# Depthwise convolution: its band matrices spread to DRAM ahead of time, and its results stored in longer runs

**Profile.** How to read it: one execution, slowest core, us unless ns; L and a number is a source line. 1 busy time by engine, 2 the same in 40 slices (tenths; PEclk the granted TensorE clock), 3 DMA queues, 4 the chain that set the end, 5 groups by cost and what they waited for, 6 DMA issues and landing times. The chain is left out here.

```text
span 3843.5 us, 47806 instructions
## 1 busy us (share of the span) xinstructions
PE 3307.7 (86%) x11093; PEld 1438.0 (37%) x11093; DVE 3110.5 (81%) x4521; ACT 2219.0 (58%) x3542; POOL 3045.7 (79%) x1670
## 2 busy tenths in 40 slices
PE   6999999998998998999999899899984579977776
PEld 1333333333333333333333333333331243446665
DVE  3888999999999999999999999999995412229995
ACT  4555666665566555566666556655551408856676
POOL 3998999999999999999999999999993000039995
PEclk8999999999999999999999999999997789989998
DMA  4666677777677676667777767666676782330001
GB/s 141 206 200 212 210 216 217 218 218 226 209 221 218 215 224 200 209 212 217 216 219 219 225 209 221 219 214 216 202 220 144 178 200 68 86 102 2 2 26 42
DMA packets 246228, 693.61 MB, mean 180 GB/s; under 512 B 120598, under 2 KB 121688, under 8 KB 194424
## 3 DMA queue, kind: packets, MB, share of 16 engines
q1 hardware_dynamic: 219864, 684.82, 59.1%
q10 hardware_dynamic: 26112, 6.30, 0.7%
HBM read 648.73 MB, written 42.29 MB: 180 GB/s over the span
## 5 line engine op out<-in xcount | busy, mean ns | idle before, releaser
L905 POOL TENSOR_TENSOR m_c_sb<-m_hs,m_c_sb 128x1024 f32<-128x1024 f32 x768 | 1794.0, 2352 | 118.3 <-DVE m_hs L808 73.7
L492 PE MATMUL m_y_ps<-m_c_sb,m_ident 128*128 128x512 f32 x3072 | 1572.7, 619 | 0.0
L808 DVE TENSOR_TENSOR_SCAN m_hs<-m_da,m_carry,m_b_ps 128x512 f32<-128x512 f32 x896 | 1112.3, 1264 | 0.0
L492 PEld LDWEIGHTS m_y_ps<-m_c_sb,m_ident 128*128 128x128 f32 x3072 | 591.3, 198 | 709.7 <-issue 630.2
L808 DVE TENSOR_TENSOR_SCAN m_hs<-m_b_ps,m_carry,m_inflow 128x512 f32<-128x512 f32 x640 | 808.3, 1263 | 0.0
L874 POOL TENSOR_TENSOR m_inflow<-m_du,m_inflow 128x1024 f32<-128x1024 f32 x320 | 753.7, 2355 | 20.3 <-DMA m_inflow<-bc_rows 18.9
L677 ACT ACTIVATE m_b_ps<-m_delta,m_scan_w 128x512 f32<-128x512 f32 x640 | 437.3, 686 | 573.3 <-DVE m_hs L808 573.3
L793 DVE TENSOR_TENSOR m_b_ps<-m_du,m_b_ps 128x512 f32<-128x512 f32 x896 | 608.6, 679 | 150.2 <-PE m_b_ps L506 145.4
L677 ACT ACTIVATE m_da<-m_delta,m_scan_w 128x512 f32<-128x512 f32 x896 | 619.2, 708 | 1.4 <-DVE m_delta L740 0.2
L1888 POOL TENSOR_SCALAR t_hn<-t_tok,t_mv,t_r 128x96 f32<-128x96 f32 x256 | 181.3, 718 | 518.7 <-ACT t_r L1720 518.6
L506 PE MATMUL m_b_ps<-m_b_parts,m_sel 96*128 96x512 bf16 x896 | 354.0, 396 | 188.8 <-DVE m_hs L808 181.7
(11 more groups left out here) (179 smaller groups left out, 3985.3 us busy)
## 6 DMA issues: line engine op xcount, KB each, us to landing
m_c_sb<-bc_rows SPq DMA_DIRECT2D x256, 1024.0 KB, 4.7
m_c_sb<-bc_rows SPq DMA_DIRECT2D x256, 512.0 KB, 6.3
m_inflow<-bc_rows SPq DMA_DIRECT2D x192, 512.0 KB, 5.7
m_inflow<-bc_rows SPq DMA_DIRECT2D x256, 256.0 KB, 7.2
seq<-m_xr SPq DMA_DIRECT2D x32, 384.0 KB, 8.4
c_band<-band_dram SPq DMA_DIRECT2D x96, 112.0 KB, 3.7
m_xa<-in_x SPq DMA_DIRECT2D x16, 384.0 KB, 6.3
m_xr<-in_x SPq DMA_DIRECT2D x16, 384.0 KB, 5.5
```

Source lines behind the costliest of these rows:

```text
L492: last = mm(y_ps[:], ident[:], c_sb[:, QUAD * (q % C_RING) + slot, :], start=False, stop=(s == QUADS_T - 1 and slot == QUAD - 1))
L808: nc.vector.tensor_tensor_scan(hs[:, u % RING, :], factor, inflow_of, carry[:, u:u + 1], ALU.mult, ALU.add).then_inc(h_ready, 1)
L905: nc.gpsimd.tensor_tensor(c_sb[:, slot + i:slot + i + 2, :], hs[:, u % RING:u % RING + 2, :], c_sb[:, slot + i:slot + i + 2, :], ALU.mult) ...
```

**Old kernel.**

| what | value |
|---|---|
| median of 3 runs | 3828.71 us (3825.76 to 3829.42) |
| profiled execution, its own time | 3845.27 us |
| span of that profile | 3843.5 us |
| TensorE busy over the span | 86% |
| VectorE, GpSimd busy over the span | 81%, 79% |
| band loads | 96 of 112 KB, 3.7 us to landing |
| row loads of the convolution | 48 of 128 KB, 3.4 us to landing |
| stores of the convolution | 96 of 64 KB, 3.3 us to landing |
| loads of the result by the MLP | 16 of 384 KB, 5.1 us to landing |

**Computes.**

```python
# layer 1: 7x7 depthwise convolution, then LayerNorm over channels and an MLP, and the residual
h = conv_general_dilated(x, conv_w, (1, 1), padding=((3, 3), (3, 3)),
                         dimension_numbers=('NCHW', 'OIHW', 'NCHW'), feature_group_count=96)
h = h + conv_b[None, :, None, None]
h = transpose(h, (0, 2, 3, 1))
h = (h - h.mean(-1)) * rsqrt(h.var(-1) + 1e-5) * ln_g + ln_b
h = gelu(h @ w1 + b1) @ w2 + b2
return transpose(h, (0, 3, 1, 2)) * layer_scale + x
```

**Change tried.** In the scan stage, ahead of each of the four pairs of a layer and two images, 24 copies from DRAM to DRAM on SyncE's queue write the full bands of 24 channels; the convolution then loads one pair of bands with one transfer, 128 runs of 1792 B. The result tensor in DRAM is laid out as channel, row, image, column, so that ScalarE's queue stores a step with two transfers, in runs of 1 KB, instead of four in runs of 256 B; the MLP's loads of it now read runs of 256 B instead of 4 KB.

```diff
+            def spread_bands(turn):
+
+                if turn == 0:
+                    sp.wait_ge(line_stored, BEGUN + 16)
+                for c in range(turn * BANDS_TURN, (turn + 1) * BANDS_TURN):
+                    line = bass.AP(line_dram.tensor, c * KSIZE * BAND, [(1, HEIGHT), (BAND, KSIZE), (1, HEIGHT)])
+                    sp.dma_start(band_dram[c].rearrange("y (d k) -> y d k", k=HEIGHT), line).then_inc(bands_stored, 16)
+
             before = None
             for l in range(LAYERS):
                 for pair in range(PAIRS):
                     base = (l * PAIRS + pair) * CHUNKS
+                    spread_bands(l * PAIRS + pair)
                     step(base, l, pair, 0, (l, pair, 2), before, False)
...
+            sp.wait_ge(bands_stored, BEGUN + 16 * CH)
...
+BANDS_TURN = CH // (LAYERS * PAIRS)
...
             def load_band(p):
-                for c2 in range(2):
-                    lo = c2 * HEIGHT
-                    line = bass.AP(band_dram.tensor, (2 * p + c2) * KSIZE * BAND,
-                                   [(1, HEIGHT), (BAND, KSIZE), (1, HEIGHT)])
-                    sp.dma_start(band[lo:lo + HEIGHT, p % T_RING, :, :], line).then_inc(band_in[p % T_RING], 16)
+                sp.dma_start(band[:, p % T_RING, :, :].rearrange("p d k -> p (d k)"),
+                             band_dram[2 * p:2 * p + 2].rearrange("c y n -> (c y) n")).then_inc(band_in[p % T_RING], 16)
...
-                sp.dma_start(cb[i % LOADS], conv_dram[b, :, k * GT:(k + 1) * GT].rearrange("c (j n) -> c j n", n=N)
+                sp.dma_start(straight(cb[i % LOADS]), conv_dram[:, k * GROWS:(k + 1) * GROWS, b, :]
                              ).then_inc(cb_in[i % LOADS], 16)
...
-                for i in range(2):
-                    for h in range(2):
-                        act.dma_start(conv_dram[:, 4 * q + 2 * h + i, :].rearrange("b (y w) -> y b w", w=WIDTH),
-                                      rows[h * HEIGHT:(h + 1) * HEIGHT, 2 * q + i, :, :]).then_inc(S["conv_stored"], 16)
+                for h in range(2):
+                    act.dma_start(conv_dram[4 * q + 2 * h:4 * q + 2 * h + 2].rearrange("c y b w -> y c (b w)"),
+                                  rows[h * HEIGHT:(h + 1) * HEIGHT, 2 * q:2 * q + 2, :, :].rearrange("y c b w -> y c (b w)")
+                                  ).then_inc(S["conv_stored"], 16)
...
-    conv_dram = nc.dram_tensor("conv_dram", (BATCH, CH, TOK), fp32, kind="Internal").ap()
-    band_dram = nc.dram_tensor("band_dram", (CH, KSIZE * BAND), fp32, kind="Internal").ap()
+    conv_dram = nc.dram_tensor("conv_dram", (CH, HEIGHT, BATCH, WIDTH), fp32, kind="Internal").ap()
+    line_dram = nc.dram_tensor("line_dram", (CH, KSIZE * BAND), fp32, kind="Internal").ap()
+    band_dram = nc.dram_tensor("band_dram", (CH, HEIGHT, KSIZE * HEIGHT), fp32, kind="Internal").ap()
```

More of the change, by code:

```diff
@@ L144, in part_consts, with mamba_stage @@
     return {"head_mask": head_mask, "ident": ident, "sel": sel, "sel2": sel2.reshape(SPLIT, -1), "keep": keep}
-def mamba_stage(nc, take, g, seq, bc_rows, conv_weights, band_dram):
+def mamba_stage(nc, take, g, seq, bc_rows, conv_weights, line_dram, band_dram):
     ctx = ExitStack()
@@ L222, in mamba_stage @@
          skip_ready, y_gated, proj_ready, out_added,
-         conv_weights_in, line_zero, line_ready, line_stored) = [sem("m_" + n) for n in (
+         conv_weights_in, line_zero, line_ready, line_stored, bands_stored) = [sem("m_" + n) for n in (
              "consts_in sel_in front_w_in taps_in scan_w_in fills_done sel_ready a_exp a_ready x_in xr_in stored "
@@ L231, in mamba_stage @@
              "skip_ready y_gated proj_ready out_added "
-             "conv_weights_in line_zero line_ready line_stored").split()]
+             "conv_weights_in line_zero line_ready line_stored bands_stored").split()]
         STEPS_L = STEPS // LAYERS
@@ L352, in _ @@
             sp.wait_ge(line_ready, BEGUN + 1)
-            sp.dma_start(band_dram, tap_line.rearrange("c d k -> c (d k)")).then_inc(line_stored, 16)
+            sp.dma_start(line_dram, tap_line.rearrange("c d k -> c (d k)")).then_inc(line_stored, 16)
             store_bc(0)
@@ L1123, in _ @@
                     load_band(2 * q + T_RING + 1)
-            sp.wait_ge(S["conv_stored"], BEGUN + 16 * CH)
+            sp.wait_ge(S["conv_stored"], BEGUN + 32 * DOUBLES)
             for i in range(LOADS):
@@ L1167, in convolve @@
                 for p in (2 * q, 2 * q + 1):
-                    pe.wait_ge(band_in[p % T_RING], BEGUN + 32 * (p // T_RING + 1))
+                    pe.wait_ge(band_in[p % T_RING], BEGUN + 16 * (p // T_RING + 1))
                 if q < 2:
@@ L1962, in build @@
         conv_weights = ConvWeights(nc, held, g)
-        stage(mamba_stage, seq, bc_rows, conv_weights, band_dram)
+        stage(mamba_stage, seq, bc_rows, conv_weights, line_dram, band_dram)
         stage(fuse_conv_stage, conv_weights, seq[LAYERS - 1], x1_dram, conv_dram, band_dram, conv_out)
```

**Forecast.** The prediction took the DMA engines to bound the convolution. Gains of 22 us there, 2 before it and 2 less about 1 at its end sum to 25, against 5 for bursts: 3809 us, 3796 to 3829 for 8 times in 10.

**After the run.** The edit hardly moved the run time (-0.48%).

The kernel with the change takes 3813.09 us (median of 9 runs, 3794.85 to 3821.82) against 3827.47 us before (median of 9 runs, 3825.76 to 3843.27): a ratio of 0.9952, with a 95% interval of 0.9931 to 0.9973. It is faster, by half a per cent. Timed twice more beside the kernel before, it gave 0.9932 (0.9907 to 0.9957) and 0.9886 (0.9850 to 0.9921); all 20 of its runs together have a median of 3804.4 us, all 64 of the kernel before 3832.9 us.

A forecast was written before the change was run, and what follows sets the result against it.

The forecast's parts named there:

- The convolution is bound by the engines of the DMA, and will fall from 104 to 82 us: Convolution: DMA engines, 94% busy, are the limit; longer runs move data faster, so 82 us, 22 us shorter.
- the prediction's sum: Convolution, DMA engine time after the change: bands 30 us, stores 23, unchanged row loads 25, together 78 us.
- Stores in runs of 1 KB give 8 of the 22 us of engine time that the change saves: Convolution: result stores (6.3 MB) at 270 GB/s need 23 us of engine time instead of 31.
- the end of the convolution: Last eight store issues, 5.26 us, become four: saves 2 us, loses about 1 on result reads of 256 B.
- The eight bands loaded ahead give 2 us: Busy stretch before the convolution: the eight bands loaded ahead give about 2 us.
- The bursts cost 5 us: Scan stage: four bursts of 24 copies, each about 16 us of issue, delay loads behind them; 5 us charged for all.
- The way to a slower kernel: Scan stage: 256 B copies at half rate stall the scan about 12 us, four times, ending at 3850 us; slower 0.12.
- The sum, 25 us less: Convolution, the stretch before it and its end together: 25 us less, before 5 us charged for the bursts.

The follow-up runs named there:

- the second trace after: The changed kernel as it is, run and traced again beside the kernel before: 3804.76 us, ratio 0.9932 (0.9907 to 0.9957).

**Why the prediction came out right, and what it missed.**

The main cause of the gain is the new way of loading the bands, in half as many transfers and in longer runs. With the old stores put back, and the copies and band loads kept, the kernel took 3804.18 us, where in the same comparison the whole change took 3804.76 and the kernel before 3837.68; its convolution took 81.2 us, against 104.3 before and 79.7 to 82.2 with the whole change. With the new stores alone the convolution took 104.4.

- *The convolution is bound by the engines of the DMA, and will fall from 104 to 82 us.* The size is right (81.3 us, the mean of three traces), the reason only half of it. Two limits lay close together. One is the engines' time, their busy share of the stretch: 0.91 x 104.3 = 95 us before and 0.94 x 79.7 = 75 after, where the prediction's sum had 78. The other is SyncE's queue, which issued 24 loads for every four steps without a gap, in 17.4 to 18.2 us, where TensorE needs 11.8. The step that failed is "the limit is the DMA engines": when only the stores were changed the engines had 6 us less to do and the convolution not one less; with long runs but the old number of band loads it still took 97.2 us with the engines busy 0.79 of the time, and with half as many loads in the old short runs 94.0 us with the engines full at 0.97. The prediction counted the bytes and left out that the change also halves the band issues.
- *Stores in runs of 1 KB give 8 of the 22 us of engine time that the change saves.* They freed 6 us (95 to 89), which alone bought nothing inside the convolution. In the end of the convolution they bought 2.1 us by themselves, 1.8 to 2.4 with the rest of the change, against 1 predicted; with the new band loads and the old stores that end took 13.0 us, where the whole change took 8.9 to 9.5.
- *The eight bands loaded ahead give 2 us.* This term was mis-sized: the fusing product, the 1x1 product ahead of the convolution, took 37.5 to 39.6 us in the traces with the old loads and 30.4 to 31.2 with the new loads and stores, 6 to 9 us less (33.8 in the one trace with the new loads and the old stores). Its last two inputs stand behind the band loads in SyncE's queue; 16 issues took 47.05 us before, 8 took 31.96 after, with the engines full in both stretches (1.04 and 1.01 by the profile's count). In the trace of before the product waited 5.88 us for these inputs, and lost 3.5 us more behind the wait: the last 16 matmuls took 10.57 us at a mean granted clock of 0.67, where in the second trace after, behind a wait of 0.87 us, they took 7.11 at 1.00.
- *The bursts cost 5 us.* They cost none that can be seen: with the copies alone the ratio was 1.0006 (0.9988 to 1.0024). The burst's 17.4 us of issue was sized well (16), and GpSimd does stall, 6.4 us after the second one, but the scan's step stays at 88.75 us through it: GpSimd is busy 82.2 us of it, so the stall just fits. The way to a slower kernel was copies at half the rate that stall the scan by 12 us each time. A rate near that came, 24 copies of 112 KB in 17.4 us, 158 GB/s, though what the trace shows full in that time is the issuing queue; the stall of the scan did not come.
- *The sum, 25 us less.* Behind the scan the traces show 31 to 40 us less. With the 5 us for the bursts taken off, the prediction had 20. The first comparison gave only 14.4 us by medians, the two later ones 33 and 35. That the first median, 3813.09 us, lies within 4 us of the 3809 predicted is luck: the gain of the stages was some 11 to 20 us larger than predicted, and slow steps in the scan, which the prediction did not know of, can move an execution by 10 to 20 us the other way.

The Trainium skill says in "DMA: Bandwidth & Descriptors", section "Why small descriptors are slow (HBM only)", that a descriptor of 256 B pays a fixed overhead of 27%; the traces agree in direction, since with the bands in long runs and the stores as before the engines' time in the convolution fell from 95 to 80 us (0.98 x 81.2). The same page of the Trainium skill says in "Issuing engines are not separate DMA queues" that the time to initiate a DMA is usually small relative to the DMA itself; in this convolution it was not, at 0.67 to 0.75 us for each of the 112 KB loads (10.78 and 12.06 us for 16), where 112 KB at the 205 to 207 GB/s of the kernel before are some 0.56 us.

What stays open is the scan. Its steps, of 88.75 us, at times run at up to 92.25 us, three to six in a row, at the start or behind the change of layer; such traces stand 17 to 29 us above 88.75 us a step in sum, the others 5 to 8. In a slow step the same 200 matmuls keep TensorE busy 85.0 instead of 81.0 us, at a mean granted clock of 0.93 instead of 0.96, while the other engines are no busier. What sets such a run of steps off is not shown. It was in all four traces of kernels without the copies and in one of six with them. Whether the copies keep it away, and so give a part of the gain, was not settled: with the copies alone no gain was measured, while the changed kernel was 15 us faster than the same kernel without them. That these steps make up the spread of the timed runs, which have no traces, is likely and not shown: of 55 further executions of the kernel before, the six with a mean granted clock of 0.937 took 3822 to 3828 us, the three with 0.927 or 0.928 took 3859 to 3867, but such a mean does not say where in the span the clock was lost.

**What to carry to other kernels.**

When the engines of the DMA look full, look at the issuing queue's own timeline as well: transfers one behind the other with no gap and no wait can be a second limit, and are one where the engines are not full beside them (0.79 busy here, in 97.2 us). The cure for one limit alone was worth a third to a half of both (7 and 10 of 22 to 25 us). Fewer and larger transfers in longer runs cured both, and the work moved for that into an earlier stage cost nothing that could be measured: the stall that it brought (6.4 us) fitted into the time that the stalled engine had to spare there. Where executions of one kernel differ by 20 us, compare two traces stage by stage and not their spans, and set the granted clock of the stages side by side.

**What the runs showed of the hardware that we had not expected.**

A load's issue is not a constant. These are the issues of the band loads (min/median/max in ns): of the kernel before, of the change with two loads a pair, of the change, and of the kernel with one load a pair in runs of 256 B.

```profile
L1081 SPq DMA_DIRECT2D c_band<-band_dram x96: 588/634/25103, 2952.0 to 3145.1; - x96
L1090 SPq DMA_DIRECT2D c_band<-band_dram x96: 444/597/4283, 2939.9 to 3124.2; - x96
L1088 SPq DMA_DIRECT2D c_band<-band_dram x48: 319/498/9800, 2941.5 to 3098.3; - x48
L1078 SPq DMA_DIRECT2D c_band<-band_dram x48: 360/1046/24159, 2956.1 to 3132.1; - x48
```

A band load of 64 partitions took 588 ns at the least to issue in runs of 256 B and 444 ns in runs of 1792 B; one of 128 partitions and twice the bytes 319 ns, or 360 ns in short runs. With the engines at 0.97 busy, the median of the last was 1046 ns. What sets these times apart is not shown.

The maxima of 24 to 25 us are single issues held back in the stretch of the fusing product, where the queue had 14 loads of 768 KB ahead of them.

TensorE's own work became shorter where it was fed more evenly: the same matmuls of the convolution kept it busy 83.6 us before and 73.3 after, at a mean granted clock of 0.87 and 0.98 (a mean over stretches at 1.2 and at 2.4 GHz).
